# The way into a layer of a selective-scan network: early weights, the selection weights, zero matmuls and the sums of a convolution

## The edit

The entry table is laid out so that `in_x`, `in_z` and the two columns of the normalisation come first, and these columns of layer 0 are loaded by a DMA of their own. The cast of the selection weights moves from ScalarE, ahead of the inverse root, to GpSimd, ahead of its tap sums. Three matmuls of zeros are issued before the input is waited for. The biases' products become a step of their own (`prepare_bias`), ahead of the variance in layer 0, and the other products of layer 0 come after the projection to `in_x`. `CONV_ORDER` is altered, VectorE's last tap and GpSimd's sum go into `P_b`, and one addition at the end joins `P_b` and `conv_sum`. Four `keep_warm` matmuls stand where one stood, ahead of the first time step.

```diff
-CONV_ORDER = ((0, 0), (0, 1), (0, 2), (1, 0), (1, 1), (0, 3), (0, 4), (1, 2), (1, 3), (1, 4))
+CONV_ORDER = ((0, 0), (1, 0), (0, 1), (1, 1), (0, 2), (0, 3), (0, 4), (1, 2), (1, 3), (1, 4))
...
+FIRST_COLS = ENTRY["dt_down"][0]
...
-            sp.dma_start(EW[0][:], entry_w[0]).then_inc(layer_in[0].sem, 16)
+            sp.dma_start(EW[0][:, 0:FIRST_COLS], entry_w[0, :, 0:FIRST_COLS]).then_inc(first_in.sem, 16)
+            sp.dma_start(EW[0][:, FIRST_COLS:], entry_w[0, :, FIRST_COLS:]).then_inc(layer_in[0].sem, 16)
             sp.dma_start(LW[0][:], layer_w[0]).then_inc(layer_in[0].sem, 16)
             sp.dma_start(pick_in, pick_w).then_inc(pick_arrived.sem, 16)
...                                                    # GpSimd
             nc.gpsimd.memset(padded[:], 0.0).then_inc(cleared.sem, 1)
+            pool.wait_ge(pick_arrived.sem, 16)
+            nc.gpsimd.tensor_copy(pick_bc[:].rearrange("p a b -> p (a b)"), pick_in).then_inc(pick_out.sem, 1)
...                                                    # ScalarE
                 square(ln_cen, ln_sq, t, P_b, next_sq, halves, halves)
+                inverse_root(ln_var, ln_rs, t, "eps6", P_c, next_rs, halves, halves)
                 if t == 0:
-                    act.wait_ge(pick_arrived.sem, 16)
-                    nc.scalar.copy(pick_bc[:].rearrange("p a b -> p (a b)"), pick_in).then_inc(pick_out.sem, 1)
                     rates(0)
-                inverse_root(ln_var, ln_rs, t, "eps6", P_c, next_rs, halves, halves)
...
-                    act.wait_ge(prep_mm[1].sem, 1)
+                    act.wait_ge(prep_mm[1].sem, 2)
+                    take_bias(nc.scalar.copy, 1, P_y).then_inc(prep_out[1].sem, 1)
                     take_prepared(nc.scalar.copy, 1, P_y).then_inc(prep_out[1].sem, 1)
...                                                    # VectorE
-                    dve.wait_ge(layer_in[t].sem, layer_in[t].at())
+                    dve.wait_ge(first_in.sem, 16)
...
                     if tap == TAPS:
-                        dve.wait_ge(conv_mm.sem, conv_mm.at(t, h + 1))
+                        dve.wait_ge(pool_tap.sem, pool_tap.at(t, (h + 1) * (ACT_TAPS - 1)))
+                        ins = nc.vector.tensor_tensor(P_b[:, part], P_b[:, part], pool_sum[:, part], ALU.add)
+                    elif tap > TAPS:
                         ins = nc.vector.tensor_tensor(conv_sum[:, part], conv_sum[:, part], P_b[:, part], ALU.add)
-                    elif tap > TAPS:
-                        dve.wait_ge(pool_tap.sem, pool_tap.at(t, (h + 1) * (ACT_TAPS - 1)))
-                        ins = nc.vector.tensor_tensor(conv_sum[:, part], conv_sum[:, part], pool_sum[:, part], ALU.add)
                     else:
...
+                        if tap + 1 == TAPS:
+                            dve.wait_ge(conv_mm.sem, conv_mm.at(t, h + 1))
+                            total = image(P_b[:, part])
...                                                    # TensorE
                 if t == 0:
+                    pe.wait_ge(cleared.sem, PADDED)
+                    for _ in range(3):
+                        nc.tensor.matmul(P_c[0:DH, 0:HALF], zeros[:], padded[:, 1:1 + HW // 2, 1:1 + HW], start=True, stop=True)
                     pe.wait_ge(x_in.sem, 16)
                     pe.wait_ge(early_in.sem, 16)
-                    pe.wait_ge(cleared.sem, ZEROS)
                     for part in halves:
                         half(P_b, sw("same_center"), xs, part).then_inc(ln_cen.sem, 1)
+                    pe.wait_ge(first_in.sem, 16)
+                    prepare_bias(t, P_y)
                 for h, part in enumerate(halves):
                     pe.wait_ge(ln_sq.sem, ln_sq.at(t, h + 1))
                     half(P_c, sw("mean_upper"), next_sq, part).then_inc(ln_var.sem, 1)
-                if t == 0:
-                    prepare(t, P_m)
-                keep_warm(2)
+                keep_warm(2, P_m)
...
                     half(P_c, in_w[:, t, 0:DI], next_nrm, part).then_inc(x_mm.sem, 1)
 
-                pe.wait_ge(prep_out[t].sem, 1)
+                if t == 0:
+                    prepare(t, P_y)
                 product(P_m, in_w[:, t, DI:2 * DI], next_nrm).then_inc(z_mm.sem, 1)
...
                 if t == 0:
+                    pe.wait_ge(prep_out[0].sem, 2)
+                    pe.wait_ge(layer_in[1].sem, layer_in[1].at())
+                    prepare_bias(1, P_y)
                     prepare(1, P_y)
-                keep_warm(1, P_y if t else P_c)
+                keep_warm(4, P_c)
                 pe.wait_ge(z_gate.sem, z_gate.at(t))
...
-                    pe.wait_ge(prep_out[1].sem, 1)
+                    pe.wait_ge(prep_out[1].sem, 2)
```

More of the change, by code:

```diff
@@ L83 @@
 ENTRY, ENTRY_COLS = columns([
-    ("in_x", 128, DI, 0), ("in_z", 128, DI, 0), ("dt_down", R, KD * DI, 0), ("dt_up", R, KD * DI, 0),
-    ("ln1_w", 128, 1, 0), ("ln1_b", 128, 1, 0), ("conv", DI, PE_TAPS * DI, 0), ("xproj", DI, 2 * 128, 0)])
+    ("in_x", 128, DI, 0), ("in_z", 128, DI, 0), ("ln1_w", 128, 1, 0), ("ln1_b", 128, 1, 0),
+    ("dt_down", R, KD * DI, 0), ("dt_up", R, KD * DI, 0), ("conv", DI, PE_TAPS * DI, 0), ("xproj", DI, 2 * 128, 0)])
 LAYER, LAYER_COLS = columns([
@@ L265, in conv_place, with take_bias @@
             return CONV_ORDER.index((h, step)) + 1
+        def take_bias(copy, t, P):
+            return copy(in_bias[:, t, :], P[:, HALF:HALF + 2])
         def take_prepared(copy, t, P):
-            copy(in_bias[:, t, :], P[:, HALF:HALF + 2])
             copy(join_w[:, t, :], P[:, HALF + 128:HALF + 256])
@@ L285, in pair_columns @@
             return slice(c, c + 1)
-        x_in, early_in, pick_arrived = (flag(n, 16) for n in ("x_in", "early_in", "pick_arrived"))
+        x_in, early_in, first_in, pick_arrived = (flag(n, 16) for n in ("x_in", "early_in", "first_in", "pick_arrived"))
         layer_in, late_in = [flag(f"layer_in_{t}", 32) for t in range(LAYERS)], flag("late_in", 32)
@@ L619, in _ @@
         def _(act):
-            act.wait_ge(x_in.sem, 16)
             act.wait_ge(early_in.sem, 16)
@@ L967, in _ @@
                     last.then_inc(in_folded[t].sem, 1)
+                    dve.wait_ge(prep_mm[t].sem, 1)
+                    take_bias(nc.vector.tensor_copy, t, P_y).then_inc(prep_out[t].sem, 1)
                 for h, part in enumerate(halves):
@@ L972, in _ @@
                 if t == 0:
-                    dve.wait_ge(prep_mm[t].sem, 1)
-                    take_prepared(nc.vector.tensor_copy, t, P_m).then_inc(prep_out[t].sem, 1)
+                    dve.wait_ge(prep_mm[t].sem, 2)
+                    take_prepared(nc.vector.tensor_copy, t, P_y).then_inc(prep_out[t].sem, 1)
                 else:
@@ L1349, in keep_warm, with prepare_bias @@
                     nc.tensor.matmul(P[:, HALF:HALF + 256], sw("center128"), SW[:, 0:256], start=True, stop=True)
+            def prepare_bias(t, P):
+                for j, name in enumerate(("in_x", "in_z")):
+                    last = nc.tensor.matmul(P[:, HALF + j:HALF + j + 1], lw(t, name), lw(t, "ln1_b"), start=True, stop=True)
+                last.then_inc(prep_mm[t].sem, 1)
             def prepare(t, P):
@@ L1357, in prepare @@
                                      start=True, stop=True)
-                for j, name in enumerate(("in_x", "in_z")):
-                    nc.tensor.matmul(P[:, HALF + j:HALF + j + 1], lw(t, name), lw(t, "ln1_b"), start=True, stop=True)
                 nc.tensor.matmul(P[:, HALF + 128:HALF + 256], lw(t, "out"), sw("same_center"),
```

## The program it belongs to

```python
def _vss_block(x, ...):
    xn = _ln(x, ln1_w, ln1_b, 1e-06)
    xz = xn @ in_proj_w.T
    xc, z = jnp.split(xz, 2, axis=-1)
    xc = lax.conv_general_dilated(xc, conv_w, (1, 1), 'SAME', ...,     # 3 x 3
                                  feature_group_count=D_INNER)         # depthwise
    xc = jax.nn.silu(xc + conv_b[None, :, None, None])
    ...                                # xs: four orders of the 1,024 tokens
    x_dbl = jnp.einsum('bkdl,kcd->bkcl', xs, x_proj_w)
    dts, Bs, Cs = jnp.split(x_dbl, [DT_RANK, DT_RANK + D_STATE], axis=2)
    dts = jnp.einsum('bkrl,kdr->bkdl', dts, dt_proj_w)
    delta = jax.nn.softplus(dts + dt_proj_b[None, :, :, None])
    ...                                # scan over tokens, sum of the orders
    y = _ln(y, out_norm_w, out_norm_b, 1e-05)
    y = y * jax.nn.silu(z)
    return x + y @ out_proj_w.T
```

## The kernel as it stood

| what | value |
| --- | --- |
| time, median of 3 (lowest to highest) | 737.12 us (737.11 to 738.29) |
| the profiled execution's own time | 734.96 us |
| span of its slowest core | 733.0 us |
| TensorE busy | 614.0 us (84%) |
| VectorE busy | 550.2 us (75%) |
| ScalarE busy | 503.6 us (69%) |
| GpSimd busy | 376.8 us (51%) |
| way into layer 0: start to the second SiLU's end | 0 to 33.9 us |
| way into layer 1: first centring's end to the second SiLU's end | 252.9 to 271.0 us |

### One profiled run, no edit

The page is one execution under the profiler, slowest core; times in us unless marked ns, Lnnn a source line. Parts: engine busy times, 40 slices in busy tenths (PEclk is TensorE's granted clock), DMA queues, the critical chain, the costliest instruction groups (busy, mean ns, idle before and its releaser), DMA issues.

```text
span 733.0 us, 7798 instructions; the slowest of 8 cores (728.5 to 733.0 us)
## 1 busy us (share of the span) xinstructions
PE 614.0 (84%) x2723; PEld 306.3 (42%) x2723; DVE 550.2 (75%) x561; ACT 503.6 (69%) x897; POOL 376.8 (51%) x185
## 2 busy tenths in 40 slices
PE   5977799889898887868877778978989899788997
PEld 2444343343433234424334333324579643333464
DVE  0768889989899586888998989972453555789635
ACT  3668978879596375897777969622246465799942
POOL 0377978969778037897897977850152100000000
PEclk9787788868689998788997989996979899999999
DMA  9544663734822005265474572200000000000000
GB/s 253 193 101 78 143 138 88 180 79 116 172 69 47 0 0 130 62 143 126 88 171 87 115 173 58 58 0 0 1 0 1 2 1 0 1 1 0 2 1 7
DMA packets 14822, 52.84 MB, mean 72 GB/s; under 512 B 2848, under 2 KB 3232, under 8 KB 14528
## 3 DMA queue, kind: packets, MB, share of 16 engines
q1 hardware_dynamic: 14784, 52.35, 30.6%
HBM read 41.72 MB, written 1.18 MB: 59 GB/s over the span
## 4 chain that ended last, share of the span: by engine, by line
PE 31%; ACT 23%; DVE 7%; issue 1%; POOL 0%; DVEq 0%; ACTq 0%
ACT fourth L726 9%; PE P_y L1338 4%; PE P_m L1424 3%; PE P_b L1424 3%; PE P_y L1464 2%; PE P_y L1671 2%; ACT delta L933 2%; ACT P_m L752 2%; ACT P_b L752 2%; DVE prod L1048 1%; ACT soft L933 1%; ACT spare L933 1%; ACT fourth L933 1%; PE P_m L1662 1%; PE P_b L1338 1%
## 5 line engine op out<-in xcount | busy, mean ns | idle before, releaser
L726 ACT ACTIVATE fourth<-padded,b_turned 128x128 f32<-128x128 f32 x496 | 152.8, 388 | 37.7 <-PE P_b L1424 37.4
L535 POOL TENSOR_TENSOR prod<-prod,spare 128x1024 f32<-128x1024 f32 x44 | 103.2, 2361 | 35.0 <-DVE prod L1048 34.9
L1424 PE MATMUL P_m<-shared_weights,fourth 128*128 128x128 f32 x256 | 48.6, 352 | 66.5 <-ACT fourth L726 56.9
L1048 DVE TENSOR_TENSOR_SCAN prod<-spare,P_m 128x1024 f32<-128x1024 f32 x32 | 72.9, 2279 | 17.9 <-ACT spare L752 13.3
L1048 DVE TENSOR_TENSOR_SCAN state<-P_m,fourth 128x1024 f32<-128x1024 f32 x32 | 72.8, 2273 | 9.0 <-ACT P_m L752 6.8
L1048 DVE TENSOR_TENSOR_SCAN prod<-spare,P_b 128x1024 f32<-128x1024 f32 x32 | 72.5, 2265 | 8.7 <-PE P_b L1424 7.5
L1424 PEld LDWEIGHTS P_m<-shared_weights,fourth 128*128 128x128 f32 x256 | 38.5, 180 | 94.1 <-ACT fourth L726 82.8
L1338 PE MATMUL P_y<-state,shared_weights 128*64 128x512 f32 x288 | 77.2, 657 | 0.8 <-DVE state L1057 0.8
L1057 DVE TENSOR_TENSOR state<-state,P_c 128x1024 f32<-128x1024 f32 (+1 forms) x66 | 74.5, 1169 | 0.0
L1338 PE MATMUL P_y<-prod,shared_weights 128*64 128x512 f32 x288 | 74.2, 634 | 0.0
L1048 DVE TENSOR_TENSOR_SCAN state<-P_b,nrm 128x1024 f32<-128x1024 f32 x30 | 68.1, 2269 | 0.0
(11 more groups left out here) (346 smaller groups left out, 1162.3 us busy)
## 6 DMA issues: line engine op xcount, KB each, us to landing
spare<-bc_store SPq DMA_DIRECT2D x86, 256.0 KB, 4.8
fourth<-bc_store SPq DMA_DIRECT2D x42, 256.0 KB, 4.9
soft<-soft SPq DMA_DIRECT2D x18, 256.0 KB, 5.6
shared_weights<-in_shared_w SPq DMA_DIRECT2D x1, 3892.0 KB, 24.1
lqhk<-delta SPq DMA_DIRECT2D x12, 256.0 KB, 5.9
entry_weights<-in_entry_w SPq DMA_DIRECT2D x2, 961.0 KB, 10.3
delta<-delta SPq DMA_DIRECT2D x6, 256.0 KB, 6.7
delta<-in_pick_w SPq DMA_DIRECT2D x1, 1024.0 KB, 11.3
```

The costliest lines, as they stand in the source:

```text
L535: last = nc.gpsimd.tensor_tensor(place(pair, dh), place(pair, dh), slots[load % 3], ALU.mult)
L726: last = nc.scalar.activation(turned_part(b, q), du_block(b), ACT.Identity, scale=b_turned[:, kk // 2, n:n + 1])
L1048: nc.vector.tensor_tensor_scan(place(pair, dh)[:, back], decay[:, back], drive[:, back], 0.0, ALU.mult, ALU.add).then_inc(scanned.sem, 1)
L1424: last = nc.tensor.transpose((P_m, P_b)[dh][:, b * 128:b * 128 + 128], turned_drive[:, dh, b * 128:b * 128 + 128], sw("ident"))
```

## Timing with the edit

Change in run time: -1.1%.

The changed kernel took 729.65 us (median) against 737.12, that is 7.5 us less; the ratio is 0.989 with a 95% interval of 0.9873 to 0.9908. One of its four executions, at 745.31 us, fell in a slower state, in which the cores of one die are granted less of TensorE's clock, and the ratios in this document leave such executions out. In the profiled execution the slowest core's span went from 733.0 to 728.0 us; the mean span of the eight cores went from 731.7 to 723.5.

The account below looks back on a forecast made before the run. The prediction took the serial way into both layers of the scan stage as bound by latency, not by an engine's total. It summed 737.1 - 6.5 - 1.5 = 729.1 us and predicted 729, 8 in 10 between 725.5 and 732.5.

Parts of the forecast that it names:

- the forecast sum of 8.0: Whole kernel: 6.5 us saved in layer 0 and 1.5 in layer 1, taking 737.1 to 729.1 us.
- ScalarE sits behind the selection weights; freed, the normalisation ends 4.6 us earlier.: Layer 0's normalisation: with the cast on GpSimd, four passes of 0.65 us end near 14.2 instead of 18.8 us.
- Its fear that GpSimd's cast would hold up GpSimd's tap sums: Convolution: the cast, perhaps twice 1.90 us, lands ahead of the tap sums; part of the 739 us case; slower 0.03.
- The zero matmuls give 4.5 us by the clock and hold the centring back by up to 1.7.: Layer 0: an earlier clock rise gives projection, variance and gate about -4.5 us; six zero instructions delay centring up to 1.7.
- the two terms: Layer 0: the clock's gain of about 4.5 us and the centring's delay of up to 1.7.
- The weight products between the projections cost 1.4 and 0.5 us.: Layer 0, between the two projections: step weights cost 1.4 us there, and about 0.5 more.
- The convolution ends 5.5 us earlier.: Layer 0, convolution's end: about -5.5 us, with ScalarE's SiLU following through the layer-1 products as before.
- A warmer clock at the first time step adds 1 us.: Layer 0, first time step: a warmer clock adds about -1 us.
- Layer 1: 1 to 2 us by the sums in PSUM.: Layer 1's convolution: holding the last tap and GpSimd's sum in PSUM should give -1 to -2 us.
- The saving on the way in counts in full.: Scan stage, both layers: transposes, scans and loads hang on the way in's end, so its saving counts in full.

## Review

### Why the prediction was right

The forecast was 729 us with a range of 725.5 to 732.5; 729.65 was measured, a ratio of 0.989 (0.9873 to 0.9908). By the ratio the gain is 8.1 us of 737.12 (6.8 to 9.4), so the forecast sum of 8.0 and the 7.5 us between the medians both lie in its interval. The main cause is the way into layer 0, whose end (VectorE's first scan, mean of the cores) moved from 49.5 to 42.6 us, by two edits: the selection weights' cast left ScalarE's queue, without which nothing is gained, and zero matmuls had TensorE's clock up before the input came. With these two alone on the old kernel the first scan started at 42.6 us as well and the ratio was 0.9939 (0.9921 to 0.9957). With the cast alone the ratio was 0.9993 (0.9960 to 1.0026), with everything but the cast's move 1.0016 (1.0004 to 1.0028), and with everything but the zeros 0.9951 (0.9925 to 0.9976), the first scan at 45.5 us. The third edit that was shown to pay is the convolution's sums in PSUM: 1.5 us on the way into layer 1. The sum had 6.5 us for layer 0 and 1.5 for layer 1, and 6.9 and 1.5 were measured; it said nothing of the scans of layer 0, which took back 0.7 us, nor of the later stages, which gave 0.5, and that these two nearly cancel is luck.

Starts and ends given without a core are means of the eight cores in one profiled execution.

Point by point:

- *ScalarE sits behind the selection weights; freed, the normalisation ends 4.6 us earlier.* Right in kind. The inverse root ended at 12.7 us instead of 18.7, 6.0 us earlier, since with the clock up centring and variance took about 2 us each on every core instead of 3.2 to 3.8. But as a term that stands by itself it was wrong: with the cast alone on GpSimd the kernel took 737.62 us against 737.52 beside it. On its slowest core the weight products and warm matmuls ahead of the projection ran for 5.5 us at the low clock and the projection started at 18.00 us, as on the same core of the old kernel (18.00). The prediction added the terms up as if each could be had alone. Its fear that GpSimd's cast would hold up GpSimd's tap sums came true on three of the eight cores, and their first scans (41.6, 42.0 and 42.6 us) were not late for it.
- *The zero matmuls give 4.5 us by the clock and hold the centring back by up to 1.7.* Without them the changed kernel's first scan started at 45.5 instead of 42.6 us: they are worth 2.9 us net, near the 2.8 that the two terms make (up to 0.3 of the 2.9 may be a later arrival of the centring's weights in that execution). The centring started 1.2 us later (6.59 against 5.35), on the last core 1.9 (7.25), as six instructions of 0.9 us from 1.9 us on would have given, and yet ended at 8.58 instead of 9.10.
- *The weight products between the projections cost 1.4 and 0.5 us.* They took 1.15 and 0.48 at the raised clock. Put back ahead of the projection, they cost nothing either: ratio 0.9871 (0.9824 to 0.9919), and the first scan came 0.9 us earlier (41.7 us). So moving them behind the projection was not a source of the gain. With them ahead of it the clock fell before the projection on one core of that kernel, and on two of the old kernel with the cast and the zeros moved; in the changed kernel it stayed up on all eight.
- *The convolution ends 5.5 us earlier.* This term was a little too small: TensorE's part of it, 5.31 us long in both, started 6.2 us earlier (17.86 against 24.07; on the two profiled slowest cores 7.0), for the reasons of the first point. Of that 0.4 us did not reach ScalarE: the second SiLU ended 5.8 us earlier (27.86 against 33.64), because on six of the eight cores it now waited 0.85 us for VectorE's sums, where the prediction had the layer-1 products as the last thing ahead of it.
- *A warmer clock at the first time step adds 1 us.* Right in size: the last softplus half ended 6.8 us earlier (30.45 against 37.20), 1.0 more than the SiLU ahead of it. The four warm matmuls are little of that: from the SiLU's end to the softplus's took 3.6 us in the old kernel and 2.6 in the changed one, and 2.8 in the old kernel with the cast and the zeros moved, which has one warm matmul there.
- *Layer 1: 1 to 2 us by the sums in PSUM.* The way into layer 1 went from 32.87 to 31.35 us, and to 32.80 with the sums back in SBUF. Beside GpSimd a tap with both operands in SBUF took 1.63 us and the same with one in PSUM 0.75; with both in SBUF it took 0.74 us once GpSimd had finished, so the 0.9 us between them is GpSimd's doing. The Trainium skill's page "SBUF — State Buffer", section "Who interferes with whom", says that a VectorE instruction with two SBUF inputs contends with a GpSimd instruction that reads SBUF, and that one with at most one such input does not, outside the modes that use two ports; these rows agree.
- *The saving on the way in counts in full.* In the mean of the cores it did: the mean span fell by 8.2 us. On the slowest core of the profiled executions it fell by 5.0, because that core of the changed kernel stood 4.5 us above its mean and that of the old kernel only 1.3. In the scans of layer 0 core 2 of the changed kernel lost 3.2 us against core 4, 1.2 of them in a stretch of 4 us in which core 2 was granted 0.66 of TensorE's clock and core 4 1.00. Over more executions this evens out: the slowest core stood 2.1 to 4.5 us above the mean in three of the changed kernel, and 1.6 to 5.8 in 24 of the old one.

Not settled: the DMA of its own for the early weights was not tried alone (with the table in one DMA and the cast and the zeros moved, the first scan came at the same 42.6 us, so it is not needed for layer 0's gain), nor the zeros alone on the old kernel; that they bring nothing without the cast's move is shown in the changed kernel's order of work only. The time from the first scan of layer 1 to the end differs by up to 2.9 us between the means of kernels that do the same there, and by up to 6 us between the cores of one execution, without a cause that these runs show.

### What to carry to other kernels

A load that lands late should not be converted by the engine that stands in the chain of a latency-bound start; give it to one that has nothing to do until the load is there, and look at what that engine must do next. Matmuls on zeros ahead of the first input paid here where TensorE then stayed busy: after an idle wait of 5.83 us the next matmuls were slow again, and on one core a wait of 2.08 us was followed by a slow projection. A short wait is no sure sign, though: the clock also fell on two cores after waits of 0.2 and 0.3 us and held on others after 0.8. The cast's move alone made no difference to the time that can be measured, and together with the zeros it brought 6.9 us at the first scan; so test an edit together with what it leans on before it is thrown out, and read all cores, since a gain on four of eight does not move the time.

### What the runs showed of the hardware

- In one execution of the old kernel with the cast alone moved, the same weight products and warm matmuls took 5.5 us on core 6 and 3.3 us on core 3, by where the clock's rise fell. In the kernel before, on core 5, the four matmuls of the centring took 3.75 us and the four of the variance 3.78, 0.94 us each, and the products from 12.75 us on were faster:

```profile
5.36 3.75 PE L1338 MATMUL P_b<-xs,shared_weights 64*128 64x512 f32 x4 [5.36 <-DMA shared_weights<-in_shared_w]
```

  With the zeros, from 1.94 us on, the clock was up by the centring on every core (at 6.0 to 7.25 us).
- The profile's granted clock reads 1.00 from the start of the span to 13 us in the kernel before, while a matmul of 128 x 512 took 0.94 us; from 17 to 21 us it reads 0.50 (the 1.2 GHz level) with the same 0.94 us, and in the convolution 1.00 (2.4 GHz) with 0.44. At the start of a program the length of a matmul, not that column, tells the level. The Trainium skill's page "TensorE: Matmul & The Clock Gate", section "Seeing it yourself", warns that the clock's trace events can be unreliable; this column is one more reason to check them against durations.
- GpSimd's cast of 128 x 2,048 elements took 1.90 us, as on ScalarE.
- VectorE's tap on 128 x 512 elements took 1.63 us with both operands in SBUF beside GpSimd's additions, 0.74 after them, and 0.75 beside them with one operand in PSUM.
